# A fused adaLN attention and channel-mix kernel: slot tables, 128-wide weight loads, two LayerNorm tiles on another engine, and two weight loads in eight parts

## The edit

Relative scores, scores and attention products load 128 columns as weights where they loaded 96 to 120 (where the buffer allows it); rows of PSUM that this adds are not read. `shh` gets 128 columns a head, and GpSimd zeroes the added 8 once. VectorE evicts LayerNorm tiles 5 and 6 in the opening, in ScalarE's place. wr and wk2 are loaded in 8 parts of 128 rows: wr one part every nine slots from slot 38 (before: two parts at slot 19), wk2 one part a slot from slot 97 (before: two parts at slot 89). All slot tables are placed anew, with 145 slots where there were 144, and the statistics of a LayerNorm tile come 6 slots ahead of its transposes where they came 5. Multiplications by wq, wk, wv, wpost, wr, wk2 and wv2 are as before.

```diff
--- before.py
+++ after.py
@@ -39,19 +39,20 @@
 
 KIND = {"ca": "col", "sa": "col", "cb": "col", "sb": "col", "ga": "mod", "gb": "mod", "wpost": "gate", "wv2": "gate"}
 MODCOL = {"sa": 0, "ca": 1, "ga": 2, "sb": 3, "cb": 4, "gb": 5}
-FILL_AT = {'cb': (30, 2), 'sb': (49, 2), 'gb': (66, 1), 'wv2': (106, 2)}
-WHOME = {"wq": (0, 8), "wk": (1, 4), "wrel": (4, 2), "wv": (2, 2), "wr": (4, 2), "wk2": (0, 2)}
-WR_AT, WK2_AT, HO_AT = 19, 89, 4
-LEN = (21, 31, 30, 32, 30)
+FILL_AT = {'cb': (29, 2), 'sb': (47, 2), 'gb': (69, 1), 'wv2': (113, 2)}
+WHOME = {"wq": (0, 8), "wk": (1, 4), "wrel": (4, 2), "wv": (2, 2), "wr": (4, 8), "wk2": (0, 8)}
+WR_AT, WK2_AT, HO_AT = 38, 97, 2
+WR_BY = 9
+LEN = (21, 33, 31, 31, 29)
 BASE = [sum(LEN[:b]) for b in range(5)]
 NSLOT = sum(LEN)
-SCS = ((0, 7, 12, 13), (2, 6, 16, 22), (5, 8, 14, 25), (2, 5, 10, 22), (0, 6, 10, 19))
+SCS = ((0, 9, 12, 15), (2, 6, 16, 20), (0, 12, 16, 25), (0, 6, 10, 20), (3, 5, 10, 19))
 SC_AT = {BASE[b] + SCS[b][i]: 4 * b + i for b in range(5) for i in range(4)}
 SLOT_SC = {gn: s for s, gn in SC_AT.items()}
-BDS = ((3, 8, 12, 13), (11, 12, 13, 18), (11, 14, 15, 16), (9, 12, 16, 17))
+BDS = ((2, 8, 11, 13), (9, 11, 13, 16), (11, 14, 15, 18), (9, 12, 14, 23))
 BD_AT = {BASE[b] + BDS[b][i]: 4 * b + 4 + i for b in range(4) for i in range(4)}
-LN_AT = {10: 7, 12: 8, 18: 9, 25: 10, 31: 11, 33: 12, 61: 13, 67: 14, 71: 15, 75: 16, 89: 17, 91: 18, 97: 19}
-POSTS = [((0, 17), (1, 19)), ((2, 3), (3, 14), (4, 29)), ((5, 7), (6, 16), (7, 25)), ((8, 9), (9, 12), (10, 19)), ((11, 2), (12, 11), (13, 17), (14, 21))]
+LN_AT = {10: 7, 11: 8, 15: 9, 27: 10, 31: 11, 33: 12, 59: 13, 67: 14, 71: 15, 80: 16, 89: 17, 95: 18, 100: 19}
+POSTS = [((0, 17), (1, 19)), ((2, 6), (3, 11), (4, 26)), ((5, 4), (6, 22), (7, 26)), ((8, 10), (9, 12), (10, 18)), ((11, 1), (12, 9), (13, 14), (14, 18))]
 UNITS = [[("v", 0, i) for i in range(8)] + [("v", 1, i) for i in range(8)]]
 UNITS += [[(k, b + 1, i) for k in "qkv" for i in range(8)] for b in range(1, 4)]
 UNITS += [[("k2", 0, i) for i in range(8)] + [("r", 0, i) for i in range(6)]]
@@ -81,8 +82,8 @@
 ORDER = [(n, c) for c in range(8) for n in ("ca", "sa")]
 ORDER += [(n, c) for n in ("ga", "wpost") for c in range(8)]
 ORDER += [x for s in sorted(STG_AT) for x in STG_AT[s] if x[0] != "wpost"]
-ATT, MSK, NRM, BDE, HEV, STS, NRX, ATP, HDO = 3, 2, 3, 0, 0, 5, 3, 4, 1
-GB_AT, SILU_AT, MIX_AT, X2_AT, N1_AT = 76, 22, 104, 75, (130, 130, 134)
+ATT, MSK, NRM, BDE, HEV, STS, NRX, ATP, HDO = 3, 2, 3, 0, 0, 6, 3, 4, 1
+GB_AT, SILU_AT, MIX_AT, X2_AT, N1_AT = 78, 21, 107, 78, (130, 134, 134)
 POS = {x: n for n, x in enumerate(ORDER)}
 USE = {(n, c): 1 + sum(1 for m, _ in ORDER[:i] if KIND[m] == KIND[n]) for i, (n, c) in enumerate(ORDER)}
 EARLY = 24
@@ -132,7 +133,7 @@
     rcq = sb("rcq", 8, F32)
     xn = [sb(f"xn{i}", 1024, BF16) for i in range(2)]
     shx = [sb(f"shx{i}", 1024, BF16) for i in range(2)]
-    shh = sb("shh", H * KW, BF16)
+    shh = sb("shh", H * 128, BF16)
     bds = [sb(f"bds{i}", H * P, BF16) for i in range(3)]
     ex = [sb(f"ex{i}", 864, BF16) for i in range(2)]
     bst = [sb(f"bst{i}", 12, F32) for i in range(3)]
@@ -175,7 +176,7 @@
     p_k2, p_r, p_v2 = sem("pe_k2"), sem("pe_r"), sem("pe_v2")
     p_at, a_at = sem("pe_rows_turned"), sem("act_rows_turned")
     d_cst, d_seq, d_ve, d_xn = sem("dv_const"), sem("dv_seq"), sem("dv_vareps"), sem("dv_xn")
-    d_tm, a_he = sem("dv_tail_mask"), sem("act_hevict")
+    d_tm, a_he, d_he = sem("dv_tail_mask"), sem("act_hevict"), sem("dv_hevict")
     d_mod, d_col, d_g0, d_wg, d_k = sem("dv_mod"), sem("dv_col"), sem("dv_gcopy"), sem("dv_wgate"), sem("dv_k")
     d_sb, d_cc = sem("dv_silu_row"), sem("dv_columns")
     d_rel, d_mask, d_nrm, d_po = sem("dv_rel"), sem("dv_mask"), sem("dv_norm"), sem("dv_post")
@@ -188,7 +189,7 @@
     a_h0, a_h1 = sem("act_h0"), sem("act_h0_tail")
     s_tr = [sem(f"xn_transposed{i}") for i in range(3)]
     a_hf = sem("act_h2")
-    g_pow, g_z = sem("pool_pow"), sem("pool_zero")
+    g_pow, g_z, g_pad = sem("pool_pow"), sem("pool_zero"), sem("pool_pad")
     v_hd = sem("dv_heads")
     USED = {"mod": d_mod, "gate": d_wg, "col": d_cc}
 
@@ -211,6 +212,9 @@
 
     def sheared(gn):
         return (s_s0[gn], 16) if gn < 2 else (s_sh[gn % 2], 16 * (gn // 2))
+
+    def evicted(n):
+        return (d_he, n - 4) if n in (5, 6) else (a_he, 1 if n == 4 else n - 5)
 
     def xbuf(n):
         if n == 3:
@@ -302,7 +306,7 @@
             r = ln_rows(n)
             t.wait_ge(d_xn, n + 1)
             if n >= 4:
-                t.wait_ge(*((a_he, n - 4 if n > 6 else 1) if n > 5 else (a_h1, 6) if n < 5 else (a_h1, 8)))
+                t.wait_ge(*((a_h1, 6) if n == 4 else (a_h1, 8) if n == 5 else evicted(4) if n == 6 else evicted(n - 1)))
             if attended[0]:
                 t.wait_ge(d_nrm, attended[0])
             if n == 0:
@@ -325,7 +329,9 @@
         def qk_unit(kind, b, ot):
             bn = BLK[b][1]
             if ot == 0 and b:
-                t.wait_ge(a_he, LN_HI[b] - 4)
+                t.wait_ge(*evicted(LN_HI[b] - 1))
+                if b == 1:
+                    t.wait_ge(*evicted(4))
                 if b == 4:
                     t.wait_ge(d_tm, 1)
             if kind == "k" and b == 0 and ot == 0:
@@ -364,6 +370,9 @@
                                  rhs=cPB[:, P * ct:P * ct + P], start=(ct == 0), stop=(ct == 7))
             m.then_inc(p_rel, 1)
 
+        def wide(h, g0, n):
+            return 128 if CW * h + g0 + 128 <= 8 * CW else n
+
         def bd(gn):
             b, gi, g0, nq = GRP[gn]
             if gi == 0:
@@ -372,7 +381,8 @@
                 t.wait_ge(d_rel, 1)
             ps = pd(("bd", gn), a_bd, gn + 1)
             for h in range(H):
-                m = t.matmul(out=ps[0:112, 0:200].rearrange("q (p h) -> q h p", h=H)[:, h, :], lhsT=qb[b % 2][:, CW * h + g0:CW * h + g0 + 112],
+                w = wide(h, g0, 112)
+                m = t.matmul(out=ps[0:w, 0:200].rearrange("q (p h) -> q h p", h=H)[:, h, :], lhsT=qb[b % 2][:, CW * h + g0:CW * h + g0 + w],
                              rhs=cRK[:, P * h:P * h + P], start=True, stop=True)
             m.then_inc(p_bd, 1)
 
@@ -384,11 +394,14 @@
             t.wait_ge(v_hd, gn + 1)
             if gn:
                 t.wait_ge(a_exp, gn)
+            else:
+                t.wait_ge(g_pad, 1)
             for h in range(H):
-                o = SC[0:kn, 512 * (h // 4) + nq * (h % 4):512 * (h // 4) + nq * (h % 4) + nq]
-                t.matmul(out=o, lhsT=k[:, CW * h + g0:CW * h + g0 + kn],
+                w = wide(h, g0, kn)
+                o = SC[0:w, 512 * (h // 4) + nq * (h % 4):512 * (h // 4) + nq * (h % 4) + nq]
+                t.matmul(out=o, lhsT=k[:, CW * h + g0:CW * h + g0 + w],
                          rhs=q[:, CW * h + g0:CW * h + g0 + nq], start=True, stop=False)
-                m = t.matmul(out=o, lhsT=shh[0:112, KW * h:KW * h + kn],
+                m = t.matmul(out=o, lhsT=shh[0:112, 128 * h:128 * h + w],
                              rhs=cID[0:112, 0:nq], start=False, stop=True)
             m.then_inc(p_sc, 1)
 
@@ -400,13 +413,13 @@
             if gn:
                 t.wait_ge(d_nrm, gn)
             if transposed[0] > 4:
-                t.wait_ge(a_he, transposed[0] - 4)
+                t.wait_ge(*evicted(transposed[0] - 1))
             if gn == 0:
                 t.wait_ge(g_z, 6)
             t.wait_ge(a_v, 2 * gn + 2)
             for h in range(H):
                 o = 512 * (h // 3) + VW * (h % 3)
-                m = t.matmul(out=AV[0:nq, o:o + VW], lhsT=w[0:kn, nq * h:nq * h + nq],
+                m = t.matmul(out=AV[0:128 if h < 7 else nq, o:o + VW], lhsT=w[0:kn, nq * h:nq * h + (128 if h < 7 else nq)],
                              rhs=v[0:kn, VW * h:VW * h + VW], start=True, stop=True)
             m.then_inc(p_av, 1)
             attended[0] = gn + 1
@@ -590,12 +603,23 @@
             v.wait_ge(*sheared(gn))
             if gn:
                 v.wait_ge(p_sc, gn)
-            v.tensor_copy(out=shh[0:112, :].rearrange("q (h k) -> q h k", h=H),
+            v.tensor_copy(out=shh[0:112, :].rearrange("q (h k) -> q h k", h=H)[:, :, 0:KW],
                    in_=shx[gn % 2][0:112, 0:H * KW].rearrange("q (k h) -> q h k", h=H)).then_inc(v_hd, 1)
+
+        def evict(n):
+            v.wait_ge(p_tr, n + 1)
+            v.wait_ge(d_col, 8)
+            v.wait_ge(d_cc, USE[("sa", 7)])
+            for b, at, lo, m in ln_dests(n):
+                for ct in range(8):
+                    i = v.tensor_scalar(out=hb[b % 3][:, CW * ct + at:CW * ct + at + m],
+                                        in0=pt_of(n)[:, 128 * ct + lo:128 * ct + lo + m], scalar1=col["ca"][:, ct:ct + 1],
+                                        scalar2=col["sa"][:, ct:ct + 1], op0=ALU.mult, op1=ALU.add)
+            i.then_inc(d_he, 1)
 
         def tail_mask():
             w = 12 + T - 8 - BLK[4][0]
-            v.wait_ge(a_he, NTILE - 4)
+            v.wait_ge(*evicted(NTILE - 1))
```

(21 more changed lines are left out.)

## The program it belongs to

```python
mod = (silu(c) @ wmod)                  # six vectors of 1024: sa, ca, ga, sb, cb, gb
ga, gb = sign * max(abs(.), 0.25)
h = layernorm(x) * (1 + ca) + sa
# local attention: 8 heads of 128, chunks of 12 queries, each sees 24 keys
q = h @ Wq.T * scale;  k = h @ Wk.T * K_SCALE;  v = h @ Wv.T
logits = q k^T + rel_shift(q (pos @ Wrel.T)^T)      # 25 relative positions
attn = softmax(50 * tanh(logits / 50))
x = x + ga * ((attn v) @ Wpost.T)
h = layernorm(x) * (1 + cb) + sb
xr = mu_r * h + (1 - mu_r) * h_prev;  xk = mu_k * h + (1 - mu_k) * h_prev
x = x + gb * sigmoid(xr @ W_r) * (relu(xk @ W_k)**2 @ W_v)
```

## Baseline

| what | value |
|---|---|
| time, median of 3 runs | 603.56 us (603.53 to 605.24) |
| profiled execution, its own time | 606.99 us |
| its span, slowest core (all: 594.3 to 605.4) | 605.4 us |
| TensorE matmul busy | 502.1 us, 83% of the span |
| TensorE weight load busy | 280.8 us, 46% |
| VectorE / ScalarE / GpSimd busy | 376.6 / 247.2 / 69.9 us |
| granted TensorE clock, mean of that core | 0.963 |
| chain that ended last | TensorE 56%, VectorE 14%, DMA 14%, issue 9%, ScalarE 4% |

### Its profile

How to read it: one execution, slowest core, us unless ns; L and a number is a source line. 1 busy time by engine, 2 the same in 40 slices (tenths; PEclk the granted TensorE clock), 3 DMA queues, 4 the chain that set the end, 5 groups by cost and what they waited for, 6 DMA issues and landing times.

```text
span 605.4 us, 10085 instructions; the slowest of 8 cores (594.3 to 605.4 us)
## 1 busy us (share of the span) xinstructions
PE 502.1 (83%) x3192; PEld 280.8 (46%) x3192; DVE 376.6 (62%) x654; ACT 247.2 (41%) x522; POOL 69.9 (12%) x102
## 2 busy tenths in 40 slices
PE   1107699986876799998899798799979999999996
PEld 1103256554633455555455455455435454545452
DVE  5875003589352667478965458945498878866263
ACT  2121930223743572345445542354406354544421
POOL 4026000001111111011201120001010101000000
PEclk9999899988889699999999999989999999999999
DMA  8999995898889568194892773445836262402021
GB/s 231 304 313 155 161 163 87 213 307 227 240 154 207 165 190 244 68 276 144 225 300 62 104 209 124 159 142 113 222 70 230 53 209 53 144 21 104 2 106 39
DMA packets 45187, 98.95 MB, mean 163 GB/s; under 512 B 18736, under 2 KB 19376, under 8 KB 45136
## 3 DMA queue, kind: packets, MB, share of 16 engines
q1 hardware_dynamic: 36880, 81.13, 44.7%
q0 software_dynamic: 8256, 17.18, 16.9%
HBM read 89.62 MB, written 17.81 MB: 177 GB/s over the span
## 4 chain that ended last, share of the span: by engine, by line
PE 56%; DVE 14%; DMA 14%; issue 9%; ACT 4%; SPq 1%; DVEq 1%; POOL 1%; ACTq 0%; POOLq 0%
PE PD L339 11%; PE PD L452 7%; PE PAV L452 6%; PE PD L350 5%; PE PD L428 5%; PE PD L440 4%; PE PSC L452 4%; DMA xc<-x_in 3%; PE PAV L440 3%; DMA x2d<-xc 2%; DMA st<-wcol 2%; ACT h L900 2%; DMA wt<-wmod 2%; PE PSC L440 2%; PE PD L419 2%
## 5 line engine op out<-in xcount | busy, mean ns | idle before, releaser
L339 PE MATMUL PD<-h,wt 128*128 128x420 bf16 (+2 forms) x592 | 116.1, 351 | 11.2 <-ACT q L886 5.7
L339 PEld LDWEIGHTS PD<-h,wt 128*128 128x128 bf16 x592 | 57.3, 100 | 58.0 <-issue 18.3
L350 PE MATMUL PD<-wt,h 128*120 128x512 bf16 (+1 forms) x320 | 76.5, 394 | 0.0
L1058 POOL TENSOR_TENSOR mv<-mv,c_nh 128x1 f32<-128x1 f32 (+1 forms) x34 | 33.6, 989 | 327.2 <-DVE mv L570 327.2
L428 PE MATMUL PD<-wt,av 128*128 128x512 bf16 (+1 forms) x264 | 61.9, 385 | 0.0
L669 DVE TENSOR_SCALAR k<-PD 128x420 bf16<-128x420 f32 (+1 forms) x40 | 23.9, 599 | 56.2 <-PE PD L339 56.0
L350 PEld LDWEIGHTS PD<-wt,h 128*120 128x120 bf16 (+1 forms) x320 | 41.9, 136 | 25.9 <-issue 3.5
L911 ACT CAST vt<-PD 120x512 bf16<-120x512 f32 (+1 forms) x40 | 23.5, 589 | 67.9 <-PE PD L350 65.0
L900 ACT ACTIVATE h<-PAV,col_sa,col_ca 128x128 bf16<-128x128 bf16 (+7 forms) x120 | 40.2, 477 | 13.9 <-PE PAV L312 13.7
L708 DVE TENSOR_TENSOR xc<-PD,xc 128x512 f32<-128x512 f32 (+1 forms) x33 | 22.5, 689 | 30.1 <-PE PD L428 28.0
L428 PEld LDWEIGHTS PD<-wt,av 128*128 128x128 bf16 (+1 forms) x264 | 25.4, 99 | 28.6 <-issue 1.5
(11 more groups left out here) (147 smaller groups left out, 852.0 us busy)
## 6 DMA issues: line engine op xcount, KB each, us to landing
st<-wcol SPq DMA_DIRECT2D x24, 512.0 KB, 7.5
xc<-x_in SPq DMA_DIRECT2D x17, 512.0 KB, 5.6
x2d<-xc SPq DMA_DIRECT2D x16, 512.0 KB, 5.6
out<-st SPq DMA_DIRECT2D x16, 512.0 KB, 2.7
xt<-x_in SPq DMA_DIRECT2D x15, 512.0 KB, 10.6
st<-wmod SPq DMA_DIRECT2D x12, 512.0 KB, 6.0
wt<-wcol SPq DMA_DIRECT2D x8, 512.0 KB, 13.9
st<-wpost SPq DMA_DIRECT2D x8, 512.0 KB, 11.3
```

What stands on the lines that cost most here:

```text
L339: m = t.matmul(out=ps[:, 0:n], lhsT=w[:, 1024 * ct + 128 * ot:1024 * ct + 128 * ot + 128], rhs=hb[b % 3][:, CW * ct + lo:CW * ct + lo + n] ...
L350: mm = t.matmul(out=ps[0:m, 0:512], lhsT=hb[b % 3][:, CW * ct + g0:CW * ct + g0 + m], rhs=wt[2][:, 1024 * ct + 512 * hf:1024 * ct + 512 * ...
L1058: g.tensor_tensor(out=mv[n % 3][0:r, 3:4], in0=mv[n % 3][0:r, 2:3], in1=cNH[0:r, :], op=ALU.pow).then_inc(g_pow, 1)
```

## On the chip

Run time went down by 6.7%.

The kernel after takes 562.5 us (median of 4 runs, 562.3 to 563.3) against 603.6 us of the kernel before beside it: ratio 0.933, 95% interval 0.931 to 0.936, so 6.7% or some 41 us faster. The prediction was 593.0 us with a range of 585.5 to 601.0.

The account below looks back on a forecast made before the run. The prediction took TensorE to bound the kernel from about 60 us on. From 603.6 us it took 6 for weight widths, 2 for the opening and 3 for slots, giving 592.6, stated as 593.0 us, range 585.5 to 601.0.

Parts of the forecast that it names:

- the term for the slots: Up to 200 us: moving wr out of the crowded stretch, with new tables shortening 20.6 us of TensorE idle, gives 3 us.
- The bound: Whole kernel: TensorE is the limit from about 60 us on, though idle for 20.6 of 95 us between 105 and 200 us.
- The loads: wr from slot 19 to 38 and later takes 4 MB out of the stretch to 200 us; 3 us together with new tables.
- The step that called the later wk2 load harmless: Load of wk2 at its later place: it still has some twenty slots before its use; no us counted.
- The widths: 128-column weight loads in relative scores, scores and attention products: near 7.5 us less TensorE time, 6 us counted as gain.
- The relative scores: Relative-score matmuls with wider weight loads: 24 ns off each of 160, 3.8 us.
- The scores: Score matmuls with wider weight loads: 108 columns need 45 ns, so about 10 ns off each of 320, 3.2 us.
- The opening: VectorE evicting tiles 5 and 6 removes 5.4 us of TensorE waits; transfers behind start no earlier, so 2 us counted.
- The strongest way to the other side: Masks, normalisation, transposes behind VectorE's staged work: some five new waits of 2 to 4 us, 606 us; slower by over 0.3%: 0.05.

## Looking back

### Why the prediction was wrong

The direction was right, the size was not: 10.6 us were forecast, some 41 were measured. The step that failed is the term for the slots, "I count 3 us" for the new tables and the move of wr together. It stands for what proved to be most of the gain.

The main cause of the gain is the new tables together with the new load places. With all tables put back, and everything else of the change kept, the kernel took 595.5 us against 562.5: 33 us. With both loads put back and the new tables kept it took 586.0: 23.5 us. The load change alone, in the kernel before, gave 4 us (598.3 us beside 602.1). The two thus overlap and cannot be added; the loads are worth much only with the new tables, while the tables, widths and opening without the load change still gave 16 us (586.0 against 602.1 us of the kernel before beside it). The traces show how: the tables decide which small transfer falls beside a large load. With the new tables and both loads put back, TensorE waited 10.3 us behind a 512 KB broadcast (the row of c) and 11.0 us behind a mask; in the kernel before, the first of these waits was 3.0 us and the second was not there.

**The bound.** "TensorE bounds the kernel from about 60 us on" was taken as if its shares of 7 to 9 tenths left little to win. Between 105 and 460 us of the kernel before, TensorE waited 14.0 us for masks and 12.0 us for normalised rows, in 24 waits of at most 3.8 us. The prediction priced the idle time of 105 to 200 us only, and only 3 of its 20.6 us. After, these two kinds of wait are 2.2 and 7.5 us; with all tables put back they are 10.4 and 13.6 us.

**Some waits cost more than they last.** In the kernel with the first 21 slots placed as before, eight 512-column matmuls behind waits of 1.74 and 2.67 us took 3.57 us at the lower clock level of 1.2 GHz; the next eight took 1.89 us at 2.4 GHz. Over the kernel the mean granted clock rose from 0.963 to 0.994. TensorE's busy time fell by 20.0 us. In stretches at half clock TensorE was busy for 37.0 us before and for 6.8 after; as such work takes half as long at full clock, an estimate of 15 of the 20 us is clock, (37.0 - 6.8) / 2. The other 5 fit the 128-wide loads: with the narrow ones put back TensorE was busy for 486.0 us instead of 482.1. Not every wait brings half clock: behind one of 1.85 us in the kernel after, sixteen 512-column matmuls took 3.62 us, at full clock. The prediction had no term for this, although the granted clocks of 0.91 and 0.88 stood in its own rows. The Trainium skill, "TensorE: Matmul & The Clock Gate", Part 1, "What's actually happening", states that TensorE runs at half clock by default and that activity releases it; this case agrees in the levels, with 3.57 against 1.89 us.

**The loads.** That moving wr takes pressure off the stretch before 200 us was right. Its size was not: with wr alone back in two parts at slot 19 the kernel took 573.7 us, 11.2 us more (10.0 by the ratios), since the row of c (a 512 KB broadcast that the second set of column scales needs) took 20.7 us to land (5.0 after) and ScalarE, VectorE and TensorE stood behind it in order, TensorE for 10.4 us. The step that called the later wk2 load harmless looked at its use alone. It mattered for what stood beside it: putting wk2 back as well cost another 12.3 us. GpSimd waited 4.3 us before it could issue wk2, and the read of sheared relative scores behind it took 18.8 us to land instead of 3.4, so that VectorE waited 11.3 us, ahead of a mask on which TensorE stood.

**The widths.** 7.5 us of TensorE were counted and 6 of them as gain; putting the narrow loads back cost 3.8 us by the medians (3.2 by the ratios, whose intervals overlap a little). The relative scores did as forecast: eight in 0.36 us instead of 0.55, which is 3.8 us over 20 groups. The scores were mis-sized: 45 ns was taken for 108 columns and 50 was measured, so about 4 ns each and not 9 to 10; at 96 columns it is 45 for 50. Eight attention products took 0.64 or 0.65 us before and 0.63 or 0.64 after. The Trainium skill, same page, "Weight-path perf modes — Fast Weight Load (FWL) and DoubleRow", states that the fast load is on at 128 weight columns with a type other than FP32 and measured at about 2 times. The pace of 25 against 49 ns agrees.

**The opening.** Counted as 2 us, since transfers behind it would absorb the rest. With ScalarE evicting tiles 5 and 6 again the kernel took 567.2 us, 4.7 us more by the medians and 3.4 by the ratios. The next block started 4.4 us later and the slowest core ended 3.6 us later: little was absorbed.

**The strongest way to the other side** named new waits behind VectorE's staged work. It pointed at the right kind of wait with the wrong sign: the new tables took 11.8 us of waits for masks and 4.5 us of waits for normalised rows away.

### What to carry to other kernels

Before a change of order is priced, add up all the waits of the engine that bounds the kernel, over the whole span and however short each one is, and add the half-clock stretches that the granted clock shows behind them. Look for large loads beside small transfers on which an in-order engine stands: such a load can cost 10 us in a single wait, and what it costs depends on where the small transfer falls. Where a change moves two things at once, undo each by itself and do one by itself; here one part was worth 23.5 us with the other and 4 us without.

### What the runs showed of the hardware that was not expected

- A burst of 128-wide loads with 25 moving columns goes at 25 ns a matmul, with 112-wide ones at 49; with 108 moving columns 50 against 54, with 96 columns 45 against 50.
- While 4 MB of wr were loaded in two transfers, a 512 KB row broadcast took 14.8 to 20.7 us to land on the slowest core of three kernels, against 5.0 to 6.4 us in the six kernels where it did not fall beside that load.
- A read of 210 KB issued right behind the two parts of wk2 took 18.8 us to land, against 3.2 and 3.4 us where it was issued ahead of that load.
- Some short waits are followed by matmuls at half clock: behind waits of 1.74 and 2.67 us eight of 512 columns took 3.57 us against 1.89. Behind a wait of 1.85 us sixteen took 3.62 us, at full clock.
